# The order of two row tiles behind the attention row, in a fused graph-attention and expert kernel

**Profiler page.** The page is one execution under the profiler, slowest core; times in us unless marked ns, Lnnn a source line. Parts: engine busy times, 40 slices in busy tenths (PEclk is TensorE's granted clock), DMA queues, the critical chain, the costliest instruction groups (busy, mean ns, idle before and its releaser), DMA issues.

```text
span 209.2 us, 6719 instructions; the slowest of 8 cores (206.1 to 209.2 us)
## 1 busy us (share of the span) xinstructions
PE 187.4 (90%) x2938; PEld 161.7 (77%) x2938; DVE 167.1 (80%) x292; ACT 142.8 (68%) x284; POOL 21.2 (10%) x30
## 2 busy tenths in 40 slices
PE   0069797999999998999999989899999999999992
PEld 0059786988888887999989869775448988888850
DVE  1454979898999999999999999858856899990152
ACT  4353644798899999999999999491571996820002
POOL 3000340320000000000000000772410000000000
PEclk9999999999999999999999999999999999999999
DMA  2899993934111000211223235555992500000002
GB/s 32 228 334 329 337 324 69 329 113 132 53 50 53 0 0 17 59 46 46 77 81 96 61 94 114 120 160 161 296 331 96 201 3 0 5 0 0 3 0 100
DMA packets 8417, 23.80 MB, mean 114 GB/s; under 512 B 1202, under 2 KB 3266, under 8 KB 6852
## 3 DMA queue, kind: packets, MB, share of 16 engines
q1 hardware_dynamic: 8388, 23.37, 36.7%
HBM read 22.83 MB, written 0.54 MB: 112 GB/s over the span
## 4 chain that ended last, share of the span: by engine, by line
PE 53%; ACT 22%; DVE 9%; DMA 6%; issue 3%; POOL 2%; SPq 2%; DVEq 0%; POOLq 0%
ACT region_g L734 19%; PE ps L395 15%; PE ps L396 15%; PE ps L397 15%; DMA region_b<-in_xT 6%; PE ps L545 3%; DVE region_x L899 2%; PE ps L549 2%; PE ps L527 1%; POOL ln_r L370 1%; POOL ln_r L384 1%; ACT region_x L708 1%; PE ps L493 1%; SPq L287 1%; DVE region_g L909 1%
## 5 line engine op out<-in xcount | busy, mean ns | idle before, releaser
L734 ACT ACTIVATE region_g<-region_b,big_s 128x256 fp8e4<-128x256 f32 x202 | 82.5, 495 | 1.2 <-DMA region_b<-s1T_dram 1.2
L545 PEld LDWEIGHTS ps<-region_w,region_g 128*128 128x128 fp8e4 x768 | 36.9, 98 | 3.2 <-issue 3.1
L545 PE MATMUL ps<-region_w,region_g 128*128 128x66 f16 x768 | 37.5, 194 | 0.7 <-issue 0.7
L549 PE MATMUL ps<-region_w,mask_u 128*128 128x66 f16 x384 | 37.0, 193 | 1.0 <-issue 1.0
L395 PE MATMUL ps<-region_b,region_g 128*128 128x256 f16 (+1 forms) x144 | 36.0, 261 | 0.3 <-DVE region_b L1223 0.2
L396 PE MATMUL ps<-region_b,region_g 128*128 128x256 f16 (+1 forms) x144 | 36.0, 261 | 0.0
L397 PE MATMUL ps<-region_b,region_g 128*128 128x256 f16 (+1 forms) x144 | 36.0, 261 | 0.0
L396 PE MATMUL ps<-region_a,region_x 128*128 128x256 f16 x128 | 34.9, 273 | 0.0
L397 PE MATMUL ps<-region_a,region_x 128*128 128x256 f16 x128 | 34.9, 273 | 0.0
L395 PE MATMUL ps<-region_a,region_x 128*128 128x256 f16 x128 | 34.9, 273 | 0.0
L549 PEld LDWEIGHTS ps<-region_w,mask_u 128*128 128x128 fp8e4 x384 | 24.7, 97 | 1.1 <-issue 1.1
(11 more groups left out here) (174 smaller groups left out, 410.8 us busy)
## 6 DMA issues: line engine op xcount, KB each, us to landing
region_b<-in_xT SPq DMA_DIRECT2D x3, 1024.0 KB, 15.8
region_g<-in_adjT SPq DMA_DIRECT2D x2, 1024.0 KB, 23.2
region_x<-in_w SPq DMA_DIRECT2D x8, 256.0 KB, 3.1
region_s<-in_w SPq DMA_DIRECT2D x8, 256.0 KB, 4.3
region_s<-in_w SPq DMA_DIRECT2D x2, 1024.0 KB, 6.4
region_g<-in_w_seqT SPq DMA_DIRECT2D x4, 256.0 KB, 6.9
region_b<-in_xT SPq DMA_DIRECT2D x2, 512.0 KB, 9.8
region_g<-in_w_seq SPq DMA_DIRECT2D x1, 1024.0 KB, 20.2
```

The costliest lines, as they stand in the source:

```text
L545: pe.matmul(acc[:, hh * 2 * V1:(hh + 1) * 2 * V1], g_f8[:, 2 * q + hh, j, own], w[:, j, hh, part * 2 * V1:(part + 1) * 2 * V1], start=(fir ...
L549: last = pe.matmul(acc.rearrange("p (h k c) -> p h k c", k=2, c=V1)[:, :, 1, :], mask_f8[:, j, own], w[:, j, :, (2 * part + 1) * V1:(2 * p ...
L734: inst = act.activation(g_f8[:, 2 * q + hh, j, :], s1_rows[:, 2 * q + hh, :], ACT.Relu, bias=big_s2[:, j, 2 * q + hh:2 * q + hh + 1], scal ...
```

**Timings so far.**

| | before |
|---|---|
| median of 3 runs | 211.04 us (210.85 to 212.39) |
| profiled execution, time / span of its slowest core | 210.93 us / 209.2 us |
| spans of the 8 cores | 206.1 to 209.2 us |
| TensorE matmul busy (PE) | 187.4 us, 90% |
| VectorE busy (DVE) | 167.1 us, 80% |
| ScalarE busy (ACT) | 142.8 us, 68% |
| GpSimd busy (POOL) | 21.2 us, 10% |
| granted TensorE clock, by core | 0.990 to 1.000 |

**Reference program.**

```python
# x (2048, 512); adj (2048, 2048); H = 16 heads, D = 512, DFF = 2048, E = 8 experts
h   = _layernorm(x)
seq = (h @ W_seq).reshape(N, H, 32)
attn = softmax(leaky_relu(s1[:, :, None] + s2[:, None, :]) + (1 - adj) * MASK_VAL)
hidden = einsum('hij,jhd->ihd', attn, seq).reshape(N, 512)
x = x + elu(hidden @ W_out + b_out)                       # x1 in the kernel

z = _layernorm(x)                                         # outer layer norm
x_attn = (_layernorm(z) * ln_g + ln_b) @ attn_w + attn_b + z
h = gelu(x_attn[expert rows] @ w1 + b1)                   # one expert per core
y = h @ w2 + b2
x = x + gelu(y @ next_w + next_b)
```

**Modification.** The same steps are computed with the same operands; their order changes on three engines, and one buffer moves.

- VectorE: `elu_low(0)` no longer stands behind the first half of the low expert weights, and tile 0's statistics come ahead of `last_out(1)`. The two halves of `expert_lo(0, ...)` go behind `last_out(1)` and behind `row_variance(1)`. `xl_low(0)` goes ahead of `elu_high(1)`, `norm_twice(1)` ahead of `bias_rows`, `dense_out(0)` ahead of `xl_low(1)`.
- TensorE: tile 0's transposes go ahead of `dense_bias(2)`, `dense_bias(3)` and `keep_clock(5)`; `dense(0)` is issued in one piece, and tile 1's transposes follow it and the bias rows instead of standing in its middle.
- ScalarE: `hidden_copy(K - 2)` goes behind the last `wattn_hi`; `norm_once` no longer waits for the low expert weights, as `xn` has another place.

```diff
-        xn = view(region_x, 0, F32, A, D)
+        xn = view(region_b, 27648, F32, A, D)
...
             out_projection(K - 1, [1], K)
-            dense_bias(2)
-            dense_bias(3)
-            keep_clock(5)
...
-            def dense(u, between):
+            def dense(u, between=None):
...
-                    if k == K // 2:
+                    if between and k == K // 2:
                         transpose_rows(*between)
...
             transpose_rows(z, 0, xh_ready, xh_turned)
-
+            dense_bias(2)
+            dense_bias(3)
+            keep_clock(5)
+            dense(0)
             pe.wait_ge(x1_done, A)
             for u in range(A):
                 bias_rows_in(u, 1)
+            transpose_rows(z, 1, xh_ready, xh_turned)
             keep_clock(4)
-            dense(0, (z, 1, xh_ready, xh_turned))
             dense(1, (z, 0, xa_ready, xa_turned))
...
             for k in range(K):
-                if k == K - 1:
-                    hidden_copy(K - 2)
                 act.activation(wattn_hi[:, k], wattn_f[:, k], ACT.Copy, scale=g_scaled[:, k:k + 1])\
                     .then_inc(wattn_hi_done, 1)
 
+            hidden_copy(K - 2)
...
                 act.wait_ge(wattn_lo_done, K)
-                act.wait_ge(wlo_done, 2)
...
             last_out(0)
-            expert_lo(0, 0)
             dve.wait_ge(x_less_one, 1)
             elu_low(0)
             elu_high(0)
-            last_out(1)
             row_statistics(0)
             row_variance(0)
-            expert_lo(0, 1)
+            last_out(1)
+            expert_lo(0, 0)
             norm_twice(0)
             elu_low(1)
+            xl_low(0)
             elu_high(1)
             row_statistics(1)
-            xl_low(0)
             row_variance(1)
+            expert_lo(0, 1)
+            norm_twice(1)
             bias_rows()
-            norm_twice(1)
             add_bias(0)
+            dense_out(0)
             xl_low(1)
-            dense_out(0)
             add_bias(1)
             xa_low(0)
             dense_out(1)
```

**Predicted.** No single engine bounds the stretch from attention row to hidden layer; xl_low(1) sets the end. VectorE's 7.3 us ahead of it start it 1.2 us later, possibly 0.5 more; 1.4 us taken gives 212.4 us, range 211.1 to 213.7.

**Effect.** The edit cost 1.2% of the run time.

| | before | after |
|---|---|---|
| median | 211.33 us (4 runs, 210.85 to 212.39) | 214.37 us (4 runs, 213.03 to 215.27) |
| ratio after / before | | 1.0122, 95% interval 1.0067 to 1.0176 |
| profiled execution, time / span of its slowest core | 210.93 / 209.2 us | 214.39 / 212.6 us |
| busy PE / DVE / ACT / POOL | 187.4 / 167.1 / 142.8 / 21.2 us | 190.6 / 166.8 / 142.7 / 20.9 us |

The changed kernel is slower by 1.2%. These are busy tenths of the page after, from its second part (40 slices, 5.3 us each); the last row is the clock that TensorE was granted.

A forecast was written before the change was run, and what follows sets the result against it.

The forecast's parts named there:

- tile 1 sets the end, not tile 0: Between attention row and hidden layer: dense(1) starts on xl_low(1), so that tile 1 operation was to set the end.
- tile 0's lead: elu_low(0) starting 1.0 us sooner; forecast as unused. Reaching the hidden layer was the strongest opposite case, 210.0 us; faster by over 1%: 0.05.
- the size of the shift at full clock: VectorE ahead of xl_low(1): 7.3 us of work, start 1.2 us later, 0.5 more if expert part and power collide; 1.4 taken.
- Two smaller steps: Tile 1 ahead of xl_low(1): projection and exponential slip 0.4 to 0.5 us; elu_low(1) still starts at about 147.0 us.
- which queue: Ahead of dense(1): VectorE's list delays xl_low(1) by 1.2 us; TensorE points the same way, tile 1's transposes following twelve matmuls.
- TensorE behind it passes on every shift: Behind xl_low(1), TensorE was to hand any delay of it on to the end; 1.4 us was taken.

**Why the prediction was right on the order and wrong on the clock.**

**The main cause.** The change is 1.2% slower (214.37 against 211.33 us) because it makes tile 1 later, and the hidden layer starts only when dense(1), the dense product of tile 1 with `attn_w`, is half done. It does so through two queues at once, VectorE's and TensorE's, worth 1.4 to 1.5 us together at full clock. These are means of the stretch from tile 0's last heads to the hidden layer: 21.09 us before, 22.50 on the four cores that kept full clock, and 22.62 on all cores with TensorE's wait filled. The longer wait that this leaves on TensorE lets its clock fall to half on four of eight cores, worth 1.5 to 1.6 us more there. With three placements taken back (tile 1's low half ahead of tile 0's dense result, the second low expert part in another wait, tile 1's transposes ahead of the bias rows) the rest of the change cost nothing: ratio 1.0001 (0.9975 to 1.0027).

**Right: tile 1 sets the end, not tile 0.** The prediction held that the low half of tile 1's rows starts dense(1) and that tile 0's lead is not used. The steps of tile 0 did come sooner (its normed rows start 9.2 us behind the reciprocal of its last heads, 145.71 - 136.52, where it was 10.3 us, 146.55 - 136.29), and nothing of it reached the hidden layer.

**Right: the size of the shift at full clock.** The prediction counted the operations that VectorE lists between tile 1's elu step and that low half, 7.3 us, plus up to 0.5 where the expert part and GpSimd's power slow each other, and took 1.4 us of loss. The trace has 7.61 us (147.42 to 155.03), with the power at 1.55 us where it was 0.71 and VectorE idle 0.60 us for it, and the loss at full clock was 1.4 to 1.5 us. Two smaller steps were off. Tile 1's last heads slipped by 0.8 us and not by 0.4 to 0.5 (their reciprocal came 7.6 us behind tile 0's, where it was 6.8), and tile 1's elu step, which was to start where it had, then waited 1.17 us for its exponential and came 0.2 us late. That the number fits so well is in part luck: TensorE's order alone, which the prediction did not add up, costs as much.

**Half right: which queue.** It said that VectorE sets the shift and that TensorE points the same way. Undoing VectorE's placements one at a time gave 0.65 us (the low half ahead of the dense result) or 0.76 us (the expert part moved). In the second, tile 1's rows were normed at 155.01 us and TensorE turned them only at 155.79, behind its bias rows. The kernel before with TensorE's order alone lost 1.3 to 1.8 us at full clock. With both VectorE placements and TensorE's bias rows put back, all of it came back. VectorE's order alone, and TensorE's taken back alone, were not run; that each queue is long enough by itself rests on the trace, where both release tile 1's transposes at 153.0 us.

**Wrong: "TensorE behind it passes on every shift".** This step took TensorE's time for dense(1) as fixed. The forecast moved the start of tile 1's low half (`xl_low(1)`) but never asked what TensorE does meanwhile: its work ahead of dense(1) ends at 154.15 us, and dense(1) starts at 155.77. After those 1.62 us the granted clock was 0.50 on four of eight cores, the matmuls came every 0.43 us and not 0.22, and dense(1) to the hidden layer took 4.86 to 5.05 us in place of 3.41. The range ended at 213.7 us, and the measured 214.37 lies above it. With twelve more idle-filling matmuls in that wait, order unchanged, all eight cores were at full clock in each of two runs, and the stretch was 22.35 to 22.67 us on every core. The time of that kernel was 213.14 us, inside the range, and 1.0088 times before (1.0058 to 1.0118). How much of the slowest core's 1.2% the clock is stays open, since the intervals overlap; the slowest core is taken in each run, and it can be one that kept its clock. On a mean core it is 0.7 us (span 210.2 us in the changed kernel, 209.5 in the filled one, 207.7 before). The 1.0088 itself is about 0.4 us more than the 1.5 us of the stretch. The profiled execution has such a rest ahead of the stretch (1.3 us on its slowest core); why it is there no run shows.

**What the change should have given.** Tile 0's lead of about 1 us was real, but in the trace before, too, TensorE stood still for tile 1 and not for tile 0. The slowest core of the kernel before:

```profile
151.81 0.66 PE L619 MATMUL ps<-ident,region_g 128*128 128x128 f32 x4 [0.38 <-DVE region_g L1199]
...
153.38 0.38 PE L397 MATMUL ps<-region_g,region_w 128*128 128x512 f16 x1
...
153.88 0.39 PE L395 MATMUL ps<-region_g,region_w 128*128 128x512 f16 x1
```

It waited 0.38 us for tile 1's normed rows, and 0.12 us (153.76 to 153.88) for tile 1's low half, ahead of dense(1). So time could come only from a step of tile 1.

**What to carry to other kernels.**

When two tiles share four engines, find the tile whose step releases the next big stage, and give that tile the first place in every queue; the other one's lead was worth nothing here. Changing one engine's order returns only as far as the next queue, so undo both before calling a placement free. For every wait that a change lengthens on TensorE, ask whether the clock will stay, and put filler or real work into the wait (here the bias rows, put between tile 1's transposes and dense(1)).

**What the runs showed of the hardware that was not expected.**

**A short wait can cost the clock, and not on every core.** Counted over the profiled executions, by the idle time of TensorE's matmuls ahead of dense(1):

| wait ahead of dense(1), us | cores at half clock in dense(1) |
|---|---|
| 1.62 (after) | 4 of 8 |
| 0.98 (low half first; expert part moved; TensorE's order alone) | 6 of 24 |
| 0.31 (filled, two runs) | 0 of 16 |
| 0.12 (before) | 0 of 8 |
| none (three placements back) | 0 of 8 |

The first and third rows differ in the filling alone; the others differ in more than the wait. Cores with the same program and the same wait differed, and on three cores the fall came only within dense(1), not at its start.

**VectorE and GpSimd held each other up in both directions.** The timeline of the kernel after on core 7, GpSimd's and VectorE's instructions side by side:

```profile
139.86 1.16 POOL L378 TENSOR_TENSOR region_g<-region_g 128x512 f16<-128x512 f32 x1
...
140.23 1.34 DVE L1165 SCALAR_TENSOR_TENSOR x<-region_w,x 128x512 f32<-128x512 f32 x1 [2.92 <-ACT region_w L814]
...
150.63 1.22 DVE L1124 SCALAR_TENSOR_TENSOR region_g<-region_x,region_g 128x1024 f16<-128x1024 f32 x1
...
150.86 1.55 POOL L384 TENSOR_TENSOR ln_r<-ln_v,minus_half 128x2 f32<-128x2 f32 x1 [4.94 <-DVE ln_v L1185]
```

`elu_low(0)` took 1.34 us beside GpSimd's subtraction, and 0.69 where it started after it; the power took 1.55 us beside the expert part, and 0.71 alone. In each of the two runs with the filled wait one core had `elu_low(0)` at its short time, and its stretch was 0.3 us shorter (22.35 and 22.38 against 22.65 to 22.67). The Trainium skill, in "SBUF — State Buffer" under "SBUF: two separate sides", states that the two engines share one port pair, which the first to start holds for its whole instruction when VectorE's has two SBUF inputs and GpSimd's reads SBUF. The trace agrees: the power ends at 152.41, 0.56 us behind the end of the expert part at 151.85, and `elu_low(0)` ends at 141.57, 0.55 us behind the end of the subtraction at 141.02.
